# Last layer of a graph network: 256 by 256 buckets, gathers that sum the bf16 parts in PSUM, weights and splits on VectorE, waits by half chunks

## The chip, the cores and the metric

One core of a Trainium2 chip runs the whole program. The metric is device time in microseconds, the median of three runs. Engines are named as in the profile: PE (TensorE's matmuls), PEld (its weight loads), DVE (VectorE), ACT (ScalarE), POOL (GpSimd), SP (SyncE, here the issuer of DMAs). An engine's own instruction queue and sequencer carry a q (SPq, PEldq).

## What is computed

Two graph layers on N = 6250 nodes of F = 32 features with E = 200000 edges (src, dst, a weight e and three attributes each), both with a layer norm before and a residual around them. The first is a chain of three spline convolutions. The second is the one that is changed:

```python
ex1 = e * x[src]
ex2 = e * x[dst]
mi = jnp.zeros_like(x).at[dst].add(ex1)
mo = jnp.zeros_like(x).at[src].add(ex2)
h = jnp.concatenate([mi, mo, x], axis=1)
h = jnp.tanh(h @ W1 + b1)
...
return jnp.tanh(h @ W4 + b4)
```

## The kernel before

The program sorts the edges first (`sort_edges`): once by destination node for the first layer, and once into buckets for the last layer, where a bucket is a pair (block of source nodes, block of target nodes). A count stage adds up, by one-hot matmuls, how many edges each cell of a table gets (L289); a place stage of 196 steps then works out each edge's place (matmuls L744 to L748) and scatters the edges by indirect DMAs of POOL (L765). One side of the tables has ND1 columns for target blocks beside 64 others, COLS = 78 together. Three convolutions follow, `bucket_rows` (which writes the edges' node numbers out as rows, L2231, in 2×NQ = 30 serial steps), then `second_layer`.

In `second_layer` all 200000 edges, padded to whole tiles of 128 per bucket, are walked in tiles. With source blocks of 256 nodes and target blocks of 512 there are 25×13 = 325 buckets and room for NT = 1888 tiles, or 236 chunks of 8 tiles. Node features lie in SBUF as three bf16 parts (`hparts`) that sum to the float32 value. For each tile:

- *rows*: SP broadcasts the edges' node numbers of a chunk to all partitions (two DMAs of 256 KB, L2322); from them DVE makes `hot_d` for the target side (L2367) and ACT makes `hot_s` for the source side by a Square (L2430) and a Relu (L2435): one-hot matrices with nodes on partitions and edges along the row.
- *blocks*: the features of the tile's target block come to `own_d` by a DMA of SP (L2331), those of its source block to `own_s` by a copy of ACT (L2426); both read the block's number from a table by a register load (L117).
- *gather*: PE multiplies one-hots with blocks, 2+4 matmuls per tile whose 96 columns hold the three parts side by side (L2510). DVE sums the three parts (L2396).
- *weights and splits*: POOL multiplies with the edge weights (L2475) and splits the messages into three bf16 parts again (L2480, L2484), 4 tiles at a time.
- *add up*: DVE makes one-hots `hot_e` with edges on partitions (L2404, 512 columns, and L2406, 256), and PE adds the messages to the sums of their blocks, 4+2 times three matmuls of 32 columns (a triplet) at an address from the table (L2527).

Buffers are double. The order of the work is written out by hand, each engine's program with its waits on semaphores: PE gathers two tiles at a time (a pair), AHEAD = 3 pairs ahead of the adding; DVE and PE hand over by pairs, POOL, ACT and SP's blocks by groups of 4 tiles, rows by chunks. SP brings the next group's blocks after the gathers of a group (`s_gat`), and the rows of chunk k+2 when the hots of chunk k are made. ACT loads its four block numbers between Square and copies.

Of the kernel before, what the change touches and what calls it, by code (L numbers as in the profile page):

```python
# [18 lines left out]
P = 128  # L19
# [4 lines left out]
SRC_SB, DST_SB = 256, 512  # L24
SRC_SHIFT, DST_SHIFT = 8, 9
NA, ND = -(-N // SRC_SB), -(-N // DST_SB)
NBUCK = NA * ND
NBLK = ND * DST_SB // P
# [5 lines left out]
def chunks_for(buckets):  # L34
    tiles = (E + (P - 1) * buckets) // P
    step = 2 * CH
    return -(-tiles // step) * 2
# [24 lines left out]
ND1 = ND + 1  # L62
# [91 lines left out]
def program(nc, x, src, dst, attr, wt, stn1_w, stn1_b, stn2_w, stn2_b, stn3_w, stn3_b, stn4_w,  # L154
            stn4_b, conv_w, conv_b, W1, b1, W2, b2, W3, b3, W4, b4, out):
    root = ExitStack()
    with root:
# [38 lines left out]
        g.tab_b = nc.dram_tensor("tab_b", (NQ * P,), I32).ap()  # L196
# [49 lines left out]
        with ExitStack() as c:  # L246
            g.hparts = sb("hparts", [P, NBLK, 3, F], BF16, c)
            g.edges = sb("edges", [P, NT, EDGE_W], F32, c)
            g.table_b = sb("table_b", [1, NQ * P], I32, c)
# [9 lines left out]
def sort_edges(g, c, x, src, dst, attr, wt):  # L259
# [49 lines left out]
    with nc.Block() as block:  # L309
# [56 lines left out]
        def _(dve):  # L366
            st = Steps(dve, s_dve)
            st.add(dve.memset(src_i[:, :], PAD_NODE))
            st.add(dve.memset(dst_i[:, :], ND * DST_SB))
# [74 lines left out]
    block_of = sbt("block_of_tile", [P, NQ], I32)  # L444
# [8 lines left out]
    with nc.Block() as block:  # L453
# [14 lines left out]
        def _(dve):  # L468
# [70 lines left out]
            st.do(dve.scalar_tensor_tensor(count_b[:, :], count_a[:, :], float(16 - ND), count_b[:, :],  # L539
                                           ALU.mult, ALU.add))  # L540
            st.do(dve.tensor_copy(block_of[:, :], count_b[:, :]))
# [38 lines left out]
        def _(sp):  # L580
# [16 lines left out]
            with nc.allow_non_contiguous_dma(reason="small tables"):  # L597
                sp.dma_start(g.tab_b.rearrange("(q p) -> p q", p=P), block_of[:, :]).then_inc(s_tab_in, 16)
# [1614 lines left out]
def bucket_rows(g, c):  # L2213
# [8 lines left out]
    with nc.Block() as block:  # L2222
        @block.sync
        def _(sp):
            sp.dma_start(g.table_b[0:1, :], g.tab_b.rearrange("(o n) -> o n", o=1)).then_inc(s_table, 16)
# [45 lines left out]
def second_layer(g, c, W1, b1, W2, b2, W3, b3, W4, b4, out):  # L2271
# [3 lines left out]
    NJD, NJS = DST_SB // P, SRC_SB // P  # L2275
    SH = CH // 2
    LOOP = NT // SH // 2
    NBS = NA * NJS
    G = 4
    AHEAD = 3  # L2280
# [5 lines left out]
    with ExitStack() as c_ps:  # L2286
        bufs = ExitStack()
        sb1 = lambda n, s, d=F32: g.sb(n, s, d, bufs)
        NG_CH, NPAIR = SH // G, SH // 2
        assert NJS == NG_CH and NJD == NPAIR  # L2290
        rows = sb1("rows3", [P, 2, 2, SH * P], F16)
        hot_d = sb1("hot_d3", [P, 2, NJD, SH * P], BF16)
        hot_s = sb1("hot_s3", [P, 2, NJS, SH * P], BF16)
        hot_e = sb1("hot_e3", [P, 2, G, DST_SB + SRC_SB], BF16)
        got = sb1("got3", [P, 2, G, 2 * F])
        prod, rest = sb1("msg3", [P, 2, G, 2 * F]), sb1("msg_rest3", [P, 2, G, 2 * F])
        low = sb1("msg_low3", [P, 2, G, 2 * F], BF16)
# [3 lines left out]
        own_d = sb1("own_d3", [P, 2, G, NJD * 3 * F], BF16)  # L2301
        own_s = sb1("own_s3", [P, 2, G, NJS * 3 * F], BF16)
        minus = sb1("minus_node3", [P, NJS])
        s_own, s_own_d = sem("s_own_s_blocks3"), [sem(f"s_own_d_blocks3{b}") for b in range(2)]
        s_minus, s_square, s_hot_s = sem("s_minus_node3"), sem("s_square3"), sem("s_hot_s3")

        pg = c_ps.enter_context(nc.psum_tensor("pg3", [P, 512], F32))
        hparts = g.hparts[:, :, :, :].rearrange("p b k f -> p (b k f)")

        MI = P  # L2310
        MO = MI + NBLK * F
        s_row, s_row_free = [sem(f"s_rows3{h}") for h in range(2)], sem("s_rows3_free")
        s_hot, s_gat, s_read = sem("s_hot3"), sem("s_gathered3"), sem("s_gathered3_read")
        s_hote, s_used = sem("s_hot_e3"), sem("s_msg3_used")
        s_prod, s_rest = sem("s_msg3_times_weight"), sem("s_msg3_rest")
        s_low, s_tick = sem("s_msg3_low"), sem("s_pool_turns3")
        with nc.Block() as block:
            @block.sync
            def _(sp):
                def bring_rows(k, half):  # L2320
                    for kind in range(2):
                        sp.dma_start(rows[:, half, kind, :],  # L2322
                                     g.local_rows[kind:kind + 1, ds(k * SH, SH), :].rearrange("o t e -> o (t e)")
                                     .to_broadcast([P, SH * P])).then_inc(s_row[half], 16)
# [374 lines left out]
```

## Time and profile before

| | µs |
|---|---|
| median of three runs | 11384.52 |
| lowest and highest run | 11377.37, 11390.43 |
| span of the profiled execution | 11351.5 |
| PE busy, DVE busy | 8343.0, 7972.5 |
| POOL busy, ACT busy | 6850.3, 4364.6 |
| the last layer's loop, from 8840 to 11291 | 2451 |

The profile is of one execution; its span runs from the first to the last instruction that it recorded. A row of the view by stretches gives, for one stretch of time, the busy time of each engine and how many instructions it ran. A row of the waits names who waited, for whom, for how long in total and how often. A row of groups names line, engine, operation, output and inputs, then the count, the busy time and the mean of one instruction in ns, and the idle time before. In a timeline a row is one instruction, or a run of like ones with a count, with its start and its length; the difference of two starts is the pitch, which can be shorter than one instruction's length.

### The profile page before, as it was taken

The numbers are of one execution on the slowest core, as the hardware profiler recorded it, in microseconds if no ns is written. First come the engines' busy times: TensorE is split into PE (matmuls) and PEld (weight loads), VectorE is DVE, ScalarE is ACT, GpSimd is POOL, SyncE is SP. The second block draws the span as 40 slices with busy tenths as digits, with TensorE's granted clock in tenths as the row PEclk, the third lists the DMA queues.
The fourth block names the chain that finished last, engine by engine and source line by source line (L and its number), as shares of the span: only waits on it lengthen the run. The fifth ranks groups of instructions, "written<-read, shape, count | busy, mean of one in ns | idle before, by whom it ended". The sixth has DMA issues, their size and how long they took to land. (4 is left out here: it accounts for less than half of the span.)

```text
span 11351.5 us, 410865 instructions
## 1 busy us (share of the span) xinstructions
PE 8343.0 (73%) x149059; PEld 7488.9 (66%) x149060; DVE 7972.5 (70%) x18151; ACT 4364.6 (38%) x11249; POOL 6850.3 (60%) x6842
## 2 busy tenths in 40 slices
PE   6666666666574566565679959898987788888888
PEld 6566655555463555555568847777776688888886
DVE  5577777776574444444458848888887788888887
ACT  0010000000352333333346624444444566666665
POOL 0277777777334777777777717777775334343333
PEclk6555555555555787787789969999999777777777
DMA  1033333332102333333332212222221344444432
GB/s 39 15 75 67 68 68 67 67 68 61 23 9 62 112 111 111 111 115 109 115 103 82 77 29 62 62 62 62 62 62 52 111 127 126 127 126 128 126 129 96
DMA packets 825177, 932.53 MB, mean 82 GB/s; under 512 B 336620, under 2 KB 581924, under 8 KB 824590
## 3 DMA queue, kind: packets, MB, share of 16 engines
q1 hardware_dynamic: 641290, 726.84, 22.9%
q0 software_dynamic: 183808, 204.63, 7.2%
q8 instruction: 50, 0.82, 0.0%
q14 instruction: 29, 0.23, 0.0%
HBM read 610.68 MB, written 134.61 MB: 66 GB/s over the span
## 5 line engine op out<-in xcount | busy, mean ns | idle before, releaser
L765 POOL DMA_INDIRECT edges_by_rank<-rank_stage,rank_idx x1568 | 1821.5, 1162 | 505.2 <-issue 475.8
L1427 POOL DMA_INDIRECT c_near_ranked<-h_rows,c_idx x1568 | 1664.9, 1062 | 477.7 <-issue 477.1
L1552 ACT ACTIVATE c_products<-c_pa 125x512 f32<-125x512 f32 x2368 | 1222.6, 603 | 1794.7 <-PE c_pa L1596 1778.7
L1879 POOL DMA_INDIRECT edges_b<-c_send_rows,c_send_idx x1184 | 1310.1, 1106 | 396.1 <-issue 355.0
L1596 PE MATMUL c_pa<-c_near_apart,c_basis 32*125 32x128 f32 x18944 | 744.9, 294 | 1013.5 <-DVE c_near_apart L1515 911.3
L289 PE MATMUL acc_s<-hot_col,hot_row 128*123 128x78 f16 x3136 | 757.0, 410 | 956.2 <-ACT start_table L721 839.9
L2527 PE MATMUL acc_mi_mo<-msg,hot_e 128*128 128x32 bf16 x11328 | 1364.5, 191 | 115.1 <-DVE hot_e L2406 99.8
L1596 PEld LDWEIGHTS c_pa<-c_near_apart,c_basis 32*125 32x125 f32 x18944 | 638.1, 195 | 1132.2 <-issue 1132.2
L289 PEld LDWEIGHTS acc_s<-hot_col,hot_row 128*123 128x123 f16 x3136 | 718.8, 320 | 990.7 <-issue 853.6
L2527 PE MATMUL acc_mi_mo<-msg_rest,hot_e 128*128 128x32 bf16 x11328 | 1338.0, 182 | 0.0
L2527 PE MATMUL acc_mi_mo<-msg_low,hot_e 128*128 128x32 bf16 x11328 | 1336.9, 182 | 0.0
L1607 PE MATMUL c_py<-c_products,c_weights 125*64 125x128 f32 x18944 | 1212.4, 283 | 0.0
L2527 PEld LDWEIGHTS acc_mi_mo<-msg,hot_e 128*128 128x128 bf16 x11328 | 1058.2, 101 | 229.0 <-issue 151.0
L2475 POOL TENSOR_TENSOR msg<-got,edges 128x256 f32<-128x256 f32 x472 | 347.9, 737 | 1425.3 <-DVE got L2396 1425.3
L1607 PEld LDWEIGHTS c_py<-c_products,c_weights 125*64 125x64 f32 x18944 | 1068.9, 141 | 58.0 <-issue 0.2
L2527 PEld LDWEIGHTS acc_mi_mo<-msg_rest,hot_e 128*128 128x128 bf16 x11328 | 1076.9, 104 | 0.0
L2527 PEld LDWEIGHTS acc_mi_mo<-msg_low,hot_e 128*128 128x128 bf16 x11328 | 1024.7, 100 | 0.0
L1497 DVE STREAM_TRANSPOSE c_near<-c_near_runs 128x2048 f32<-128x2048 f32 x74 | 271.4, 3667 | 1068.0 <-DMA c_near_runs<-near_by_rank,c_near_run_idx 1031.0
L744 PE MATMUL pg_s<-start_table,hot_turned 123*128 123x78 f32 x3136 | 1018.2, 446 | 0.0
L2038 ACT ACTIVATE c_products<-c_pa 125x256 f32<-125x256 f32 x2368 | 710.7, 384 | 799.2 <-PE c_pa L2121 799.2
L2404 DVE TENSOR_SCALAR hot_e<-iota,edges 128x512 bf16<-128x512 f16 x1888 | 772.8, 409 | 201.0 <-PE acc_mi_mo L2527 199.3
L2430 ACT ACTIVATE hot_s<-rows,minus_node 128x1024 bf16<-128x1024 f16 x472 | 542.1, 1148 | 937.4 <-PE pg L2510 928.8
(402 smaller groups left out, 21082.3 us busy)
## 6 DMA issues: line engine op xcount, KB each, us to landing
own_d<-hparts SPq DMA_DIRECT2D x1888, 96.0 KB
rows<-local_rows SPq DMA_DIRECT2D x472, 256.0 KB, 3.9
hi_rows_in<-hi_rows SPq DMA_DIRECT2D x392, 256.0 KB
c_dst_rows_in<-dst_rows SPq DMA_DIRECT2D x148, 512.0 KB
near_by_rank<-c_near_ranked SPq DMA_DIRECT2D x98, 768.0 KB
rows_both<-hi_rows SPq DMA_DIRECT2D x196, 196.0 KB
near_h<-c_near_h SPq DMA_DIRECT2D x74, 512.0 KB
c_near<-near_h SPq DMA_DIRECT2D x148, 256.0 KB, 2.7
```

The costliest lines, as they stand in the source:

```text
L289: last = pe.matmul(acc[0:ROWS, bank, at:at + COLS], hot_row[:, half, :, q], hot_col[:, half, :, q], start=False, stop=True, skip_group_che ...
L744: pe.matmul(pg[:, half, bank, at:at + COLS], turned[0:ROWS, half, q * P:(q + 1) * P], table[0:ROWS, half, bank, at:at + COLS], start=True, ...
L765: pool.indirect_dma_start(g.ranked, bass.IndirectOffsetOnAxis(idx[:, r, q:q + 1], 0), stage[:, r, q, :], None, bounds_check=last_rank, oob ...
L1427: pool.indirect_dma_start(near[:, b, q, :], None, g.h1_rows, bass.IndirectOffsetOnAxis(idx[:, b, q:q + 1], 0), bounds_check=last_node, oob ...
L1552: last = act.activation(by_round[:, half, r, rnd], pa[0:K3, r, 0:TR * P].rearrange("p (f e) -> p f e", f=width), ACT.Copy)
L1596: last = pe.matmul(pa[0:K3, r, 0:TR * P].rearrange("p (f j s) -> p f j s", j=TR, s=2)[:, :, j, :], basis[at, q // HALF, q % HALF, :], apar ...
L1607: last = pe.matmul(py[n * width:(n + 1) * width, 0:P], weights[:, f, :], outer[:, half, f, :], start=(f < KP), stop=(f >= width - KP))
L1879: pool.indirect_dma_start(g.edges_b, bass.IndirectOffsetOnAxis(sending.idx[:, n, q:q + 1], 0), sending.rows[:, n, q, :], None, bounds_chec ...
L2038: last = act.activation(by_round[:, half, r, rnd], pa[0:K3, r, 0:TR * P].rearrange("p (e f i) -> p e f i", e=REP, f=F)[:, 0], ACT.Copy)
L2404: dve.tensor_scalar(hot_e[:, gr % 2, q, 0:DST_SB], g.iota16[:, :], g.edges[:, ds(t, 1), 1:2].rearrange("p a b -> p (a b)"), None, ALU.is_e ...
L2430: act.activation(hot_s[:, half, j, :], rows[:, half, 0, :], ACT.Square, bias=minus[:, j:j + 1]).then_inc(s_square, 1)
L2527: last = pe.matmul(acc[:, ds(sb0 * (nj * F) + (j * F + col), F)], hot_e[:, b, q, hot0 + j * P:hot0 + (j + 1) * P], part[:, b, q, side * F: ...
```

## The change

Target blocks become 256 nodes wide like source blocks: 25×25 = 625 buckets, room for 2192 tiles or 274 chunks, ND1 = 27 and COLS = 91 in the tables, NQ = 18. The table of blocks holds offsets that are already multiplied, in pairs. In `second_layer`:

- each part of a block gets its own matmul of 32 columns, and PSUM sums parts and node halves: 2 sides × 6 matmuls per tile; DVE's sum of parts is gone;
- the multiplication with the weight reads PSUM and moves with both splits from POOL to DVE; POOL has no work in the loop;
- the add-up has 2+2 triplets per tile;
- `own_d` blocks are half as wide (48 KB per DMA), and SP issues all 8 of a chunk together, after both gathers of the chunk two before;
- waits are by chunk or half chunk; PE gathers a half chunk and then adds up a half of the chunk before; every engine loads a chunk's table values at once (PE 16, SP and ACT 8 each).

```diff
-SRC_SB, DST_SB = 256, 512
+SRC_SB, DST_SB = 256, 256
...
-ND1 = ND + 1
+ND1 = NBLK * P // DST_SB + 1
...
             @block.sync
...
-                def bring_blocks(n, b):
-                    both = load_values(nc, mybir.EngineType.SP, g.table_b[0:1, ds(n * G, G)], NA * 16 - 1)
-                    for q in range(G):
-                        d = nc.s_assert_within(both[q] & 15, min_val=0, max_val=ND - 1,
...
+                def bring_blocks(i, half):
+                    cols = load_values(nc, mybir.EngineType.SP, g.table_b[0:1, ds(i * (2 * SH) + half * SH, SH), 0],
+                                       (ND - 1) * WIDE)
+                    for q in range(SH):
+                        sp.dma_start(own_d[:, half, q, :],
+                                     hparts[:, ds(cols[q] * 3, 3 * WIDE)]).then_inc(s_own_d[half], 16)
...
+                with sp.Fori(0, TURNS - 1) as i:
+                    for half in range(2):
+                        sp.wait_ge(s_hot, i * 2 + (half + 1))
+                        sp.wait_ge(s_source, i * 2 + (half + 1))
+                        bring_rows(i + 1, half)
+                        sp.wait_ge(s_gat, i * 4 + (half + 1) * 2)
+                        bring_blocks(i + 1, half)
             @block.vector
...
+                def times_weight(i, half, h):
+                    dve.wait_ge(s_gat, i * 4 + (half * 2 + h + 1))
+                    dve.tensor_tensor(prod[:, half, h * Q:(h + 1) * Q, :],
+                                      pg[:, h * Q * 2 * F:(h + 1) * Q * 2 * F].rearrange("p (t f) -> p t f", t=Q),
...
+                def chunk(i, half, first, follows):
+                    if not first:
+                        dve.wait_ge(s_used, i * 2 + (half - 1))
+                    times_weight(i, half, 0)
+                    for q in range(6):
+                        edge_hots(i, half, q)
+                    if follows:
+                        dve.wait_ge(s_row[1 - half], i * 32 + (half + 1) * 32)
+                        for j in range(NJ):
+                            hot = node_hot(1 - half, j)
+                        hot.then_inc(s_hot, 1)
+                    times_weight(i, half, 1)
+                    edge_hots(i, half, 6)
+                    split_rest(i, half)
+                    edge_hots(i, half, 7)
+                    split_low(i, half)
...
-                            dve.tensor_reduce(got[:, gr % 2, pair % 2 * 2:pair % 2 * 2 + 2, :]
...
             @block.scalar
...
+                def sources(i, half):
+
+                    cols = load_values(nc, ACTE, g.table_b[0:1, ds(i * (2 * SH) + half * SH, SH), 1], (NA - 1) * WIDE)
+                    for j in range(NJ):
+                        square(half, j)
+                        for q in range(j * SH // NJ, (j + 1) * SH // NJ):
+                            act.activation(own_s[:, half, q, :], hparts[:, ds(cols[q] * 3, 3 * WIDE)], ACT.Copy)
+                        last = equal(half, j, i * (2 * NJ) + (half * NJ + j + 1))
+                    last.then_inc(s_source, 1)
...
+                        act.wait_ge(s_row[half], i * 32 + 32)
+                        act.wait_ge(s_gat, i * 4 + (half - 1) * 2)
+                        sources(i, half)
-            @block.gpsimd
...
             @block.tensor
...
+                def ready(i, half):
+                    pe.wait_ge(s_hot, i * 2 + (half + 1))
+                    pe.wait_ge(s_source, i * 2 + (half + 1))
+                    pe.wait_ge(s_own_d[half], i * (SH * 16) + SH * 16)
+
+                def gather(i, half, h, waits):
+
+                    if waits:
+                        pe.wait_ge(s_read, i * 4 + (half * 2 + h))
+                    for q in range(h * Q, (h + 1) * Q):
+                        for side, hot, own in ((0, hot_s, own_s), (1, hot_d, own_d)):
+                            at = (q * 2 + side) * F
+                            for n in range(NJ * 3):
+                                last = pe.matmul(pg[:, at:at + F], hot[:, half, n // 3, q * P:(q + 1) * P],
+                                                 own[:, half, q, n * F:(n + 1) * F],
+                                                 start=(n == 0), stop=(n == NJ * 3 - 1))
                     last.then_inc(s_gat, 1)
...
+                def add_up(i, half, h, cols):
+                    for q in range(h * Q, (h + 1) * Q):
+                        for side, col in ((0, MI), (1, MO)):
+                            for j in range(NJ):
                                 for part in (upper(prod), upper(rest), low):
...
+                def chunk(i, half, last):
+
+                    ready(i, half)
+                    cols = blocks_of(last, 1 - half)
+                    for h in range(2):
+                        gather(i, half, h, True)
+                        if h == 0:
+                            pe.wait_ge(s_low, i * 2 + half)
+                        add_up(last, 1 - half, h, cols)
```

How the instructions stand now is seen best on three engines. On PE, in the loop of the last layer, the gather of a pair of tiles stood before the triplets of the pair that is added up (`pg` are the gathered features in PSUM, `acc_mi_mo` the sums, ISA a register instruction):

```order
L2510 MATMUL pg<-own_s,hot_s 128x96 x2
L2510 MATMUL pg<-own_d,hot_d 128x96 x4
L2510 MATMUL pg<-own_s,hot_s 128x96 x2
L2510 MATMUL pg<-own_d,hot_d 128x96 x4
L2518 REGISTER_ALU
L2527 REGISTER_ALU
L2527 ISA
L2527 MATMUL acc_mi_mo<-msg,hot_e 128x32
L2527 MATMUL acc_mi_mo<-msg_rest,hot_e 128x32
L2527 MATMUL acc_mi_mo<-msg_low,hot_e 128x32
```

After the change the chunk begins with the load of its table values, which stands ahead of the first gather:

```order
L2445 REGISTER_ALU
L116 ISA
L116 TENSOR_LOAD table_b
L2452 REGISTER_ALU
L2457 MATMUL pg<-own_s,hot_s 128x32 x6
L2457 MATMUL pg<-own_d,hot_d 128x32 x6
```

Four such pairs of rows make half a chunk's gather of 48 matmuls; 16 triplets follow, each one ISA and three matmuls of 32 columns as before. The load stood between a gather and its triplets before, once per four pairs of tiles.

On SP, at the end of the rows of a chunk and the start of its blocks, before the change:

```order
L2322 ISA
L2322 DMA rows<-local_rows 128x1024
L2322 ISA
L2322 DMA rows<-local_rows 128x1024
L2344 ISA
L117 ISA
L117 TENSOR_LOAD table_b
L2331 REGISTER_ALU
L2331 ISA
L2331 DMA own_d<-hparts 128x384
```

and after it:

```order
L2340 REGISTER_ALU
L2318 ISA
L2318 DMA rows<-local_rows 128x1024
L2318 ISA
L2318 DMA rows<-local_rows 128x1024
L2343 REGISTER_ALU
L116 ISA
L116 TENSOR_LOAD table_b
L2326 ISA
L2326 DMA own_d<-hparts 128x192
```

Each DMA of a block has one register instruction ahead of it where it had two; 8 follow one load, where 4 did. Ahead of the load stands the wait for both gathers of a chunk (L2343), ahead of the rows the waits for the hots.

On ACT, at a chunk's first Square (`hot_s<-rows`) and its copies, before:

```order
L2435 ACTIVATE hot_s<-hot_s,onecol 128x1024
L2430 ACTIVATE hot_s<-rows,minus_node 128x1024
L117 TENSOR_LOAD table_b
L2426 ISA
L2426 ACTIVATE own_s<-hparts 128x192
```

and after:

```order
L2436 ISA
L116 ISA
L116 TENSOR_LOAD table_b
L2411 ACTIVATE hot_s<-rows,minus_node 128x1024
L2425 ISA
L2425 ACTIVATE own_s<-hparts 128x192
```

The load went from behind the Square to ahead of it, and behind the wait for the chunk's rows.

## Rows read from the trace of the kernel before

**Rows 1.** By stretches: length, busy PE, PEld, DVE, ACT, POOL, PEclk, DMA, GB/s.

```profile
8840.00:11291.00 2451.00, 2149.26 (x45312) 1967.11 (x45312) 2128.30 (x5658) 1506.13 (x2829) 964.34 (x1416) 0.76 0.42 126
```

**Rows 2.** The waits in the last layer's loop.

```profile
POOL msg L2475 <- DVE got L2396: 1425.3, 472, 116.7
ACT hot_s L2430 <- PE pg L2510: 928.8, 469, 10.9
DVE hot_e L2404 <- PE acc_mi_mo L2527: 199.3, 387, 1.1
```

**Rows 3.** Groups by line and form, same stretch; what DVE's sum of parts costs.

```profile
L2396 DVE TENSOR_REDUCE got<-pg 128x128 f32<-128x384 f32 x944 | 518.9, 550 | 118.0 <-PE pg L2510 114.7 <-issue 0.2
```

**Rows 4.** Timelines of PE: triplets behind a gather, and a gather of two tiles.

```profile
10003.87 0.19 PE L2527 MATMUL acc_mi_mo<-msg_rest,hot_e 128*128 128x32 bf16 x1
...
10004.46 0.19 PE L2527 MATMUL acc_mi_mo<-msg_low,hot_e 128*128 128x32 bf16 x1
10004.50 0.20 PE L2527 MATMUL acc_mi_mo<-msg,hot_e 128*128 128x32 bf16 x1
...
10004.62 0.21 PE L2527 MATMUL acc_mi_mo<-msg,hot_e 128*128 128x32 bf16 x1
...
10012.93 0.34 PE L2510 MATMUL pg<-own_s,hot_s 128*128 128x96 bf16 x2
...
10013.69 0.18 PE L2527 MATMUL acc_mi_mo<-msg,hot_e 128*128 128x32 bf16 x1
```

**Rows 5.** The line of the table loads, by engine; ns minimum/median/maximum.

```profile
L117 ACTq TENSOR_LOAD <-table_b x471: 304/309/518, 8843.9 to 11278.4; - x157
L117 SPq TENSOR_LOAD <-table_b x471: 295/303/516, 8849.8 to 11273.5; - x157
...
L117 PEldq TENSOR_LOAD <-table_b x236: 587/644/927, 8856.8 to 11281.9; - x118
```

**Rows 6.** Timeline of SP: four blocks, then two rows.

```profile
10004.63 2.54 SPq L2331 DMA_DIRECT2D own_d<-hparts  x4
10009.23 0.87 SPq L2322 DMA_DIRECT2D rows<-local_rows  x2
```

**Rows 7.** The tile of the rows: DVE's hot_d (ns minimum/median/maximum) and landings.

```profile
L2367 DVE TENSOR_SCALAR hot_d<-rows,nodecol x938: 472/829/872, 8843.4 to 11271.6; 128x1024 bf16<-128x1024 f16 x188
...
DMA to landing us min/median/max: 3.0/3.9/5.1
```

**Rows 8.** Timeline of ACT, half a chunk's hots and copies.

```profile
10004.04 1.15 ACT L2430 ACTIVATE hot_s<-rows,minus_node 128x1024 bf16<-128x1024 f16 x1 [2.69 <-PE pg L2510]
10005.10 1.11 ACT L2426 ACTIVATE own_s<-hparts 128x192 bf16 x4
10006.11 1.13 ACT L2435 ACTIVATE hot_s<-hot_s,onecol 128x1024 bf16<-128x1024 bf16 x1
```

**Rows 9.** Timeline of DVE, comparisons of 256 columns while POOL rests.

```profile
10861.14 0.27 DVE L2406 TENSOR_SCALAR hot_e<-iota,edges 128x256 bf16<-128x256 f16 x1
10861.34 0.34 DVE L2404 TENSOR_SCALAR hot_e<-iota,edges 128x512 bf16<-128x512 f16 x1
```

**Rows 10.** Timelines of PE: the count stage, and a step of the place stage.

```profile
199.69 15.67 PE L289 MATMUL acc_s<-hot_col,hot_row 128*123 128x78 f16 x69
...
1405.02 0.30 PE L746 MATMUL pg_s<-hot_col,same_hi 128*128 128x64 f16 x1
1405.14 0.21 PE L748 MATMUL pg_s<-hot_col,same_a 128*128 128x14 f16 x1
1405.18 0.48 PE L744 MATMUL pg_s<-start_table,hot_turned 123*128 123x78 f32 x1
```

**Rows 11.** Groups by line, 600 to 2300: the place stage's scatters.

```profile
L765 POOL DMA_INDIRECT edges_by_rank<-rank_stage,rank_idx x1155 | 1349.0, 1168 | 351.8 <-issue 350.3 <-DVEq L702 0.9 <-ACT rank_stage L726 0.6
```

**Rows 12.** The line that writes out the transposed rows.

```profile
L2231 SPq DMA_DIRECT2D local_rows<-rows x30: 320/332/343, 8783.2 to 8827.2; - x30
```

More of the change, by code:

```diff
@@ L35, in chunks_for @@
     tiles = (E + (P - 1) * buckets) // P
-    step = 2 * CH
-    return -(-tiles // step) * 2
+    return -(-tiles // CH)
 NCHK_B = chunks_for(NBUCK)
@@ L2308, in second_layer @@
         hparts = g.hparts[:, :, :, :].rearrange("p b k f -> p (b k f)")
[L2310 to L2316, printed above, removed]
+        MI, MO = 0, NBLK * F
@@ L2413, in _, with edge_hots @@
-                with dve.Fori(0, LOOP - 1) as i:
-                    two_chunks(i, True)
-                two_chunks(LOOP - 1, False)
+                def edge_hots(i, half, q):
+                    for side, column in ((0, 1), (1, 0)):
+                        dve.tensor_scalar(hot_e[:, half, q, side, :], g.iota16[:, :],
+                                          g.edges[:, ds(i * (2 * SH) + (half * SH + q), 1), column:column + 1]
+                                          .rearrange("p a b -> p (a b)"), None, ALU.is_equal)
@@ L2421, in _ @@
             def _(act):
-                def take_blocks(n, b):
-                    both = load_values(nc, ACTE, g.table_b[0:1, ds(n * G, G)], NA * 16 - 1)
-                    for q in range(G):
-                        a = both[q] >> 4
-                        last = act.activation(own_s[:, b, q, :], hparts[:, ds(a * (NJS * 3 * F), NJS * 3 * F)], ACT.Copy)
-                    last.then_inc(s_own, 1)
                 def square(half, j):
@@ L2487, in _ @@
+                act.wait_ge(s_minus, 1)
+                for half in range(2):
+                    act.wait_ge(s_row[half], 32)
+                    sources(0, half)
+                with act.Fori(1, TURNS) as i:
+                    for half in range(2):
+                        act.wait_ge(s_row[half], i * 32 + 32)
+                        act.wait_ge(s_gat, i * 4 + (half - 1) * 2)
+                        sources(i, half)
             @block.tensor
@@ new lines, in chunk @@
+                def chunk(i, half, last):
[6 more added lines that the diff above has]
+                        add_up(last, 1 - half, h, cols)
+                ready(0, 0)
+                for h in range(2):
+                    gather(0, 0, h, h > 0)
+                chunk(0, 1, 0)
@@ L2550, in second_layer @@
+                with pe.Fori(1, TURNS) as i:
+                    chunk(i, 0, i - 1)
+                    chunk(i, 1, i)
+                cols = blocks_of(TURNS - 1, 1)
+                pe.wait_ge(s_low, NC)
+                for h in range(2):
+                    add_up(TURNS - 1, 1, h, cols)
         bufs.close()
```

255 lines of the change are left out of this document (69 added, 186 removed).

## The prediction

> **What bounds the kernel now.** Read first the busy time by stretches, to find the stretch that the edit lives in. The last layer's loop takes 2451 µs [rows 1]; the loop runs 236 chunks, so 10.39 µs per chunk. PE is busy 2149 µs and DVE 2128 µs of it, ACT 1506, POOL 964. Read then the waits of that stretch [rows 2]: POOL waits 1425 µs for DVE's sums and ACT 929 µs for PE's gathers, so both follow; DVE waits only 199 µs for PE. PE and DVE bound the loop together: DVE is busy 2128/236 = 9.0 µs per chunk. Part of that is POOL's doing: a hot_d comparison takes 472 ns at best and 829 in the median [rows 7], and the short form belongs to moments when POOL does nothing. Outside the loop only the tables that grow with the number of target blocks matter.
>
> **DVE and POOL after the change.** POOL leaves the loop, so its three operations and its stretching go. DVE loses four sums of 550 ns [rows 3] and gets, per chunk, sixteen comparisons of 256 columns (pitch 0.20 µs, from one start to the next [rows 9]), two of hot_d (0.47 each), two weight products of 256 columns and two splits of 512. Products and splits have no row on DVE. Their nearest is the sum: it reads 384 float32 columns of PSUM in 550 ns [rows 3], 1.43 ns each, so 0.37 and 0.73 µs; I bound them by half of that and by a third on top. Sum 16×0.20 + 2×0.47 + 2×0.37 + 2×0.73 = 6.3 µs, between 5.2 and 7.1.
>
> **PE.** Per tile it issues as many pairs of weight load and matmul as before: by the code 6+18 become 12+12; the 236 chunks become 274. Two prices matter. First, pairs of 32 columns follow each other at 27 ns: 22 steps from 10003.87 to 10004.46 [rows 4]. Second, where the register work of a triplet (one register instruction, three matmuls at a run-time address) sets the pace, triplets start 0.12 µs apart (10004.50, 10004.62) [rows 4]. The gathers of two tiles, 12 matmuls of 96 columns, took from 10012.93 to 10013.69, 0.76 µs [rows 4], so four tiles 1.52; as 48 matmuls of 32 columns four tiles take 48×0.026 = 1.25: a small gain. The 16 triplets of a half chunk take 16×0.080 = 1.3 µs where the sequencer is ahead, 2.0 where it isn't. It gets ahead while gathers stream: nearly 8 triplets at 80 ns are seen behind a gather of 0.8 µs, so behind one of 1.25 I let a half chunk hold PE for 1.2 to 1.5. The load of 16 table values has no row: PE's 8 values take 644 ns, 4 values elsewhere 309 [rows 5], so 84 ns for each further value and 1.3 in all; bounds 0.65 (no growth) and 1.3, taken 1.2, near the slope. PE alone: 0.3 (waits) + 1.2 + 2×1.25 + 2×1.5 = 7.0 µs per chunk, between 5.9 and 8.2.
>
> Here a page speaks against the change. The rows show a pair with a weight load of 128 columns every 27 ns [rows 4]. The Trainium skill, TensorE: Matmul & The Clock Gate, section LDWEIGHTS (loading the stationary operand), gives a load the time of its columns at 1.2 per ns, 107 ns for these, and its next section measures about twice that speed for the fast load: 53 ns, an estimate from that page. By that rule the 52608 pairs of the new loop would need 2790 µs, by the rows' 27 ns 1420. The trace disagrees with the page at half of its figure, so the rule enters as a rival only.
>
> **The ring that I expect to decide.** In the new code three engines hang on each other, each in order, and the order of SP's queue closes a ring over three chunks. SP brings the target blocks of chunk k+2 once the gather of chunk k is done, and only behind them in its queue the rows of chunk k+3; ACT makes its hots from these rows and copies its source blocks; PE gathers chunk k+3 when both are there. The legs:
> - SP, blocks: its load of 8 values, 0.7 (309 ns for 4 values [rows 5] doubled, with its register instruction), and 8 issues. Four took 2.54 µs with 0.49 for the last, a pitch of 0.685 [rows 6]; of two register instructions one goes, 0.06 less: 8×0.625 = 5.0. Together 5.7, between 5.5 and 6.2.
> - Rows: two issues 0.87 [rows 6], then 3.9 to land [rows 7]: 4.8. Landings go from 3.0 to 5.1, so 3.9 to 6.0. What SP waits for ahead of these rows (both hots of chunk k+1) is met by then.
> - ACT: its load, 0.7, now ahead of the Square; then twice Square to copies 1.06, four copies 1.01, Relu about 1.08 [rows 8]: 6.3. Together 7.0, between 6.7 and 7.3.
> - PE: waits 0.4, load 1.2, gather of a half 1.25, 16 triplets of the chunk before 1.2, second half 1.25: 5.3, between 4.4 and 6.2. The second half's wait for DVE's first product is covered by those triplets (0.4 against 1.2).
> - Four hand-overs between engines at about 0.1 (an allowance): 0.4.
>
> Sum 23.2 µs per three chunks, **7.75 µs per chunk**; ends 20.7/3 = 6.9 and 26.3/3 = 8.8 if all err one way. The engines alone would need less: ACT 7.0, SP 0.7+5.0+0.87 and its waits 6.9, PE 7.0, DVE 6.3. So none binds alone, and ACT's load and SP's issues lie on the path, where neither was before.
>
> Loop: 274×7.75 = 2124, plus 24 for filling and draining (an allowance of three chunks, the length of the ring) = 2148 µs, against 2451: −303.
>
> **Outside the loop.** The count stage is PE alone: 69 matmuls of 78 columns in 15.67 µs, 227 ns each [rows 10]. Now they have 91. There a 64-column matmul takes 0.12 and a 14-column one 0.04 (starts 1405.02, 1405.14, 1405.18) [rows 10], 1.6 ns per column: 1568 matmuls × 13 × 1.6 ns = 33 µs; bounds 16 (half of it) and 59 (227/78 = 2.9 ns per column). The place stage runs 196 steps on POOL's scatters, in the rows busy 1349 µs and idle 351.8, of which 350.3 is their own issue [rows 11]: POOL waits for nobody. DVE and PE get, by the wider tables, some 0.3 and 0.8 µs more per step of 11.8 and hide behind it; without that cover at most 0.9×196 = 170. The transposed rows go out in 30 serial steps, 8783.2 to 8827.2 [rows 12], 1.5 each; 36 now, +9. Loading 16% more edges and the like: +4. Sum +46.
>
> Net −303+46 = −257. The profiled span is 11351.5, the median of the runs 33 above it; taken off the median, 11384.5−257 = **11127 µs**. The main case alone, with 7.25 to 8.25 per chunk: 10990 to 11265.
>
> **Rivals.**
> - *The ring doesn't close* (rows land early, SP runs ahead) and the engines' own 7.0 binds: 274×7.0+24 = 1942, so 11384.5−509+46 = 10922. For: landings of 3.0 occur. Against: all legs would have to lie at their low ends. 0.14.
> - *PE's sequencer becomes the bound: slower.* If it can't get ahead behind gathers of 48 and a triplet costs 0.17 µs, a chunk takes 0.3+1.3+2.5+32×0.17 = 9.5, less 0.3 of the load beside the stream: 9.2. Then 274×9.2+24 = 2545, 11384.5+94+46 = 11525. It decides from 274×P+24 = 2405, P = 8.7. For: 0.12 is what register work costs at its shortest. Against: nearly 8 triplets at 80 ns behind a shorter gather. 0.10.
> - *Weight loads bind.* The loop grows with its pairs, 45312 to 52608: 2451×1.161 = 2846, 11826. Against: the 27 ns pitch [rows 4]. 0.02. (It is the page's rule above.)
> - *It doesn't do what it says*: DVE is relieved, but the ring stands at 26 µs, 8.7 per chunk, and 16% more chunks eat the gain: about 11388. 0.03.
> - *The place stage loses its cover*, +170 on the main case: 11297. For: PE and DVE hand work to each other there. Against: POOL waits for neither [rows 11]. 0.06.
>
> **Numbers.** A measurement of this kernel can tell about 0.2% (23 µs) from no change. Main case 0.65; with the first rival and the last, faster 0.85; same 0.03; slower 0.12. The range 10900 to 11330 takes in those three and leaves out the slower ones.
>
> **What would show it.** In the changed profile: a loop near 2150 µs; POOL idle in it; ACT's Square waiting for rows, PE's first gather of a chunk for ACT's blocks, SP for PE's gathers; blocks issued 0.62 apart; a PE load of 1.2; hot_d at 0.47. The forecast is wrong if PE waits on its own issue alone, if triplets start 0.15 or more apart throughout, if rows land after more than 5 µs, or if the stages before 8720 grow by over 60.

## The result: 11339.99 µs, a gain of 45 where 257 were forecast

The changed kernel takes 11339.99 µs (median of 5 runs, 11325.75 to 11343.51) against 11384.52: ratio 0.996, 95% interval 0.9948 to 0.9972. On a second chip, 11 runs gave 0.9979 (0.997 to 0.9988). It is faster, by a sixth of what was forecast, and the median lies 10 µs above the range.

In the profile (span 11324.0, before 11351.5) the last layer went from 2450 µs, first gather to last add-up (8840.4 to 11290.8), to 2400 (8862.3 to 11262.6). That is −50 where −303 was forecast. The chunk takes 8.74 µs: ACT's first Square starts at 8855.96, that of the last chunk, 273 chunks later, at 11243.09. The loop begins 22 µs later, where +46 was forecast for what stands ahead of it.

The last layer's stretch of the changed kernel, the same columns as [rows 1]:

```profile
8840.00:11291.00 2451.00, 1678.30 (x52676) 1626.59 (x52675) 1619.74 (x6039) 1727.40 (x3296) 0.00 (x0) 0.69 0.37 103
```

PE fell from 2149 to 1678 and DVE from 2128 to 1620, POOL is idle as announced, and still the time hardly moved: PE, DVE and ACT now have about a third of the stretch free each. Who they wait for stands in the waits, 8850 to 11250, against [rows 2]:

```profile
DVE msg L2364 <- PE pg L2457: 780.9, 273, 9.0
...
PE pg L2457 <- issue: 746.3, 272, 17.7
ACT hot_s L2411 <- issue: 646.4, 264, 17.5
```

DVE waits for PE's gathers; PE and ACT wait for "issue", their own sequencers, once per chunk. The page puts these waits down to the sequencers because a table load stands behind each wait and is the last thing before the work. What the sequencers did then stands in the line of the table loads (ns minimum/median/maximum), against [rows 5]:

```profile
L116 SPq TENSOR_LOAD <-table_b x274: 1662/1666/1899, 8850.5 to 11238.4; - x137
L116 ACTq TENSOR_LOAD <-table_b x274: 1714/1813/1941, 8854.0 to 11241.2; - x137
L116 PEldq TENSOR_LOAD <-table_b x273: 1102/1156/1292, 8870.3 to 11249.6; - x137
```

SP's 8 values take 1.67 µs and ACT's 1.81, where the forecast had 0.7 for each. PE's 16 take 1.16, as forecast. The difference between them is the layout: the table now holds pairs, PE reads both of a pair, SP and ACT one of the two, so their words lie 8 bytes apart. (That this is the cause is shown by the runs below, not by these rows.)

The ring can be followed through one turn. SP's timeline, blocks of one chunk and the rows behind them:

```profile
10004.37 5.02 SPq L2326 DMA_DIRECT2D own_d<-hparts  x8
10009.71 0.87 SPq L2318 DMA_DIRECT2D rows<-local_rows  x2
```

ACT's, on the chunk of these rows, its first Square and its last Relu:

```profile
10015.81 1.15 ACT L2411 ACTIVATE hot_s<-rows,minus_node 128x1024 bf16<-128x1024 f16 x1 [2.04 <-issue]
...
10020.96 1.13 ACT L2416 ACTIVATE hot_s<-hot_s,onecol 128x1024 bf16<-128x1024 bf16 x1
```

PE's, the first matmul behind the gather that released SP, and the same chunk's first gather and the first matmul behind its second:

```profile
10002.29 0.19 PE L2471 MATMUL acc_mi_mo<-msg,hot_e 128*128 128x32 bf16 x1
...
10023.66 0.31 PE L2457 MATMUL pg<-own_s,hot_s 128*128 128x32 bf16 x6 [2.15 <-issue]
...
10027.86 0.18 PE L2471 MATMUL acc_mi_mo<-msg,hot_e 128*128 128x32 bf16 x1
```

From 10002.29 to 10027.86 it is 25.6 µs for three chunks. Between the gather's end and the first block lie 2 µs, SP's load; between 10013.87, where ACT's load begins, and the Square another 1.9, that load; ahead of 10023.66 PE's 1.16. Averaged over 204 chunks in the middle of the loop, from starts and ends in the trace:

| leg of the ring | forecast | measured |
|---|---|---|
| gather's end to SP | 0.4 (all hand-overs) | 0.16 |
| SP: load, first issue, eight blocks | 5.7 | 6.80 = 1.67 + 0.12 + 5.01 |
| rows: SP's wait, issue, landing | 4.8 | 4.93 |
| ACT: load, hots and copies | 7.0 | 8.15 = 1.81 + 0.05 + 6.29 |
| PE: waits, load, gather, triplets, gather | 5.3 | 6.01 = 0.31 + 1.16 + 0.16 + 4.38 |
| sum, per three chunks | 23.2 | 26.05 |

In the same 204 chunks SP's load begins 0.16 behind the gather's end on the mean, ACT's 0.20 behind the landing of the rows and PE's 0.31 behind ACT's Relu. Each leg starts when the one before it ends: the ring is closed.

### The profile page after: what moved, and what is told of

Its sections match the earlier page's. It is cut to its first block and busy times, and to the rows that moved or that the text cites. A ratio compares the mean times of both kernels' runs of the same rounds, so it can differ in the third digit from the quotient of the medians.

```text
span 11324.0 us, 413420 instructions
## 1 busy us (share of the span) xinstructions
PE 7898.4 (70%) x156361; PEld 7182.9 (63%) x156362; DVE 7526.6 (66%) x18528; ACT 4596.4 (41%) x11707; POOL 5888.5 (52%) x5426
## 5 line engine op out<-in xcount | busy, mean ns | idle before, releaser
L288 PE MATMUL acc_s<-hot_col,hot_row 128*123 128x91 f16 x3136 | 761.6, 410 | 936.0 <-ACT start_table L721 822.6
L2457 PE MATMUL pg<-own_s,hot_s 128*128 128x32 bf16 x13152 | 704.1, 186 | 753.3 <-issue 748.3
L744 PE MATMUL pg_s<-start_table,hot_turned 123*128 123x91 f32 x3136 | 1050.1, 454 | 0.0
L2457 PEld LDWEIGHTS pg<-own_s,hot_s 128*128 128x128 bf16 x13152 | 514.1, 103 | 781.1 <-issue 780.3
L2471 PE MATMUL acc_mi_mo<-msg,hot_e 128*128 128x32 bf16 x8768 | 952.5, 192 | 1.3 <-DVE msg_low L2376 1.3
L2471 PE MATMUL acc_mi_mo<-msg_rest,hot_e 128*128 128x32 bf16 x8768 | 953.1, 184 | 0.0
L2471 PE MATMUL acc_mi_mo<-msg_low,hot_e 128*128 128x32 bf16 x8768 | 952.9, 184 | 0.0
L2358 DVE TENSOR_SCALAR hot_e<-iota,edges 128x256 bf16<-128x256 f16 x4384 | 924.5, 278 | 0.0
L2411 ACT ACTIVATE hot_s<-rows,minus_node 128x1024 bf16<-128x1024 f16 x548 | 625.1, 1141 | 679.1 <-issue 646.4
L2471 PEld LDWEIGHTS acc_mi_mo<-msg_rest,hot_e 128*128 128x128 bf16 x8768 | 837.9, 106 | 0.0
```

Source lines behind the costliest of these rows:

```text
L288: last = pe.matmul(acc[0:ROWS, bank, at:at + COLS], hot_row[:, half, :, q], hot_col[:, half, :, q], start=False, stop=True, skip_group_che ...
L744: pe.matmul(pg[:, half, bank, at:at + COLS], turned[0:ROWS, half, q * P:(q + 1) * P], table[0:ROWS, half, bank, at:at + COLS], start=True, ...
L2358: dve.tensor_scalar(hot_e[:, half, q, side, :], g.iota16[:, :], g.edges[:, ds(i * (2 * SH) + (half * SH + q), 1), column:column + 1] .rear ...
L2457: last = pe.matmul(pg[:, at:at + F], hot[:, half, n // 3, q * P:(q + 1) * P], own[:, half, q, n * F:(n + 1) * F], start=(n == 0), stop=(n ...
L2471: last = pe.matmul(acc[:, ds(cols[q * 2 + side] + (col + j * F), F)], hot_e[:, half, q, side, j * P:(j + 1) * P], part[:, half, q, side * ...
```

## The experiments

Three theories were put to them. Theory 1: the ring holds, and its two loads of spaced words were mis-sized. Theory 2: 8 values cost SP and ACT 1.7 however they lie. Theory 3: there is no ring; ACT alone, 8.15 and some waiting, sets the pace. A chunk's time below is measured as above, first Square to last; ratios are to the kernel before on the same chip.

**The yardstick**, the changed kernel beside the later runs. 

> The changed kernel again, as the yardstick for the others on this chip: ratio to the kernel before 0.996, 8.7 us per chunk, loads of 1.67 on SP and 1.81 on ACT.

Measured: 0.9979 (0.997 to 0.9988), 8.72 µs per chunk.

**Packed loads on both engines.** DVE copies the two columns of the table apart once, ahead of the loop.

```diff
+            for k in range(2):
+                st.do(dve.tensor_copy(g.planes[0:1, k, :], g.table_b[0:1, :, k]))
...
-                    cols = load_values(nc, mybir.EngineType.SP, g.table_b[0:1, ds(i * (2 * SH) + half * SH, SH), 0],
+                    cols = load_values(nc, mybir.EngineType.SP, g.planes[0:1, 0, ds(i * (2 * SH) + half * SH, SH)],
                                        (ND - 1) * WIDE)
```

and the same on ACT with plane 1. 

> The changed kernel, with the block numbers also laid out as two packed rows, from which SP and ACT load their 8 values; PE loads its 16 as before. Theory 1 (the ring over three chunks holds, and was mis-sized by the loads that pick every second word, 1.67 on SP and 1.81 on ACT): packed loads of 8 cost about 0.65 each, the ring of 26.05 shrinks by 1.02 and 1.16 to 23.9, 7.95 per chunk instead of 8.69, so 200 us less than the changed kernel: near 11130. Theory 2 (8 values cost SP and ACT that much however they lie): loads stay at 1.7 and 1.8, time near 11335. Theory 3 (no ring; ACT alone sets the pace, 8.15 of work and about 0.5 of waiting): ACT's turn falls to 7.5, near 11010.

Measured: 11113.68, ratio 0.9783 (0.9766 to 0.9799), 7.94 per chunk. The line of the loads:

```profile
L116 SPq TENSOR_LOAD <-table_planes x267: 521/524/539, 8902.5 to 10999.7; - x134
...
L116 ACTq TENSOR_LOAD <-table_planes x266: 544/554/672, 8904.0 to 10994.4; - x133
```

1.67 became 0.52 and 1.81 became 0.55: the layout alone costs more than two thirds of the load. Theory 2 falls. Ring: 26.05 − 1.15 − 1.26 = 23.6, 7.9 per chunk, and 7.94 was measured; 0.78 × 274 = 214 µs had gone into gaps of four bytes. Theory 3 wanted 7.5.

**On SP alone, on ACT alone.**

> Packed load on SP alone, ACT as in the changed kernel. Theory 1 (ring): 26.05 - 1.02 = 25.03, 8.34 per chunk, 95 us less: near 11240. Theory 2 (layout does not matter): near 11335. Theory 3 (ACT alone): no change, near 11335.

> Packed load on ACT alone, SP as in the changed kernel. Theory 1 (ring): 26.05 - 1.16 = 24.9, 8.30 per chunk, 107 us less: near 11230; together with the run on SP alone the two gains add up to that of both. Theory 2: near 11335. Theory 3 (ACT alone): ACT falls to 7.5 and SP's own turn of 8.15 to 8.3 takes over, 110 to 150 less.

Measured: SP alone 0.9885 (0.9869 to 0.9902), 8.33 per chunk; ACT alone 0.991 (0.9894 to 0.9927), 8.46. SP's load was not ACT's, and yet the chunk became 0.4 shorter: Theory 3 falls. SP alone came out as worked from the ring (8.34; with the 0.52 that the load then took, 8.30). ACT alone gave 0.26 × 274 = 71 of its 107 µs, two thirds: the ring was short enough there that SP's own turn became the bound. SP's waits in that kernel, which were 187.1 µs with both packed:

```profile
SPq L116 <- PE pg L2461: 7.7, 24, 0.8
```

SP almost never waits for PE any more. Its turn (1.67 + 0.12 + 5.01 + 0.46 + 0.87 and the loop's registers) was expected at 8.15 to 8.3 and is 8.4. So the two gains do not add up one by one; together they give more than their sum.

**All 16 values, as they lie.** SP and ACT load the pairs and use every second value.

```diff
-                    cols = load_values(nc, mybir.EngineType.SP, g.table_b[0:1, ds(i * (2 * SH) + half * SH, SH), 0],
-                                       (ND - 1) * WIDE)
+                    cols = load_values(nc, mybir.EngineType.SP, g.table_b[0:1, ds(i * (2 * SH) + half * SH, SH), :]
+                                       .rearrange("o t k -> o (t k)"), (ND - 1) * WIDE)[0::2]
```

> The changed kernel, but SP and ACT load all 16 values of a chunk as they lie (pairs, one behind the other) and use every second one. If it is the step of two words that costs, 16 values in a row cost about 1.1 as on PE, less than 8 with gaps: ring 26.05 - 0.57 - 0.70 = 24.8, 8.26 per chunk, 115 us under the changed kernel, ratio to before 0.986. If the price goes by the number of values (0.21 each on SP), 16 cost 3.3 and the ring 29.4: 9.8 per chunk, 300 us slower, ratio 1.023.

Measured: 0.9852 (0.9836 to 0.9869), 8.28 per chunk.

```profile
L116 SPq TENSOR_LOAD <-table_b x242: 967/977/997, 8915.7 to 10893.4; - x121
L116 ACTq TENSOR_LOAD <-table_b x242: 1006/1074/1181, 8918.9 to 10896.7; - x121
```

Twice the values in 0.98 instead of 1.67 µs, from the same tile: it is the step between words that makes them dear, neither their number nor the tile. Per value, SP pays 0.21 with gaps and 0.06 without.

**Rows issued early.** SP issues the rows of chunk k+3 after two of the eight blocks of chunk k+2.

```diff
+                        if then is not None and q == 1:
+                            then()
...
+                        def rows_next():
+                            sp.wait_ge(s_hot, i * 2 + (half + 2))
+                            sp.wait_ge(s_source, i * 2 + (half + 2))
+                            bring_rows(i + 1 + half, 1 - half)
```

> The loads as in the changed kernel; only SP's order differs: the rows of chunk k+3 are issued after two of the eight blocks of chunk k+2, as soon as the hots of chunk k+1 are made. Theory 1 (the ring is closed by SP's order): rows go out some 4 us earlier, the ring opens, and the engines' own turns remain, ACT 8.15 and SP 8.15 to 8.3: about 8.25 per chunk, 120 us less, near 11215; ACT no longer waits for rows. Theory 2 says nothing here. Theory 3 (ACT alone, its waiting not due to SP's order): near 11335. If rows and blocks disturb each other, landings over 5 us and a slower kernel.

Measured: 0.9912 (0.9896 to 0.9929), 8.42 per chunk: 0.30 × 274 = 82 of the 120 µs, two thirds of the gain. SP's load now starts 1.57 after the gather's end instead of 0.16, so SP is late, and its own turn of 8.4 is the bound.

**Rows issued by POOL**, which is idle; loads as slow as in the changed kernel.

```diff
-                        bring_rows(i + 1, half)
...
+            @block.gpsimd
+            def _(pool):
...
+                        pool.wait_ge(s_hot, i * 2 + (half + 1))
+                        pool.wait_ge(s_source, i * 2 + (half + 1))
+                        bring_rows(i + 1, half)
```

> The changed kernel with its slow loads; the rows are issued by POOL, which is idle, instead of by SP behind the blocks. Nothing else. The ring over three chunks is cut; what remains is ACT's turn (1.81 + 6.29 and hand-overs, 8.2), SP's 7.3, a ring over two chunks through the blocks (0.16 + 1.67 + 0.12 + 5.01, landing 1.8, PE 6.0: 14.8/2 = 7.4): 8.2 to 8.3 per chunk, 120 us under the changed kernel, ratio 0.986. If SP's order has no part in it: 8.69 and 0.997.

Measured: 11076.67, 0.9715 (0.9699 to 0.9732), 7.71 per chunk, more than twice the gain expected. With the same loads and the same work on ACT, PE and DVE, moving two issues out of SP's queue takes 1.0 µs off each chunk. Not all of that is the ring, for SP's turn of 8.4 also loses the two issues, 0.87. The run before this one left SP its work, changed its order alone and took 0.30 off: together the two show that SP's order closed the ring and that SP's turn was the next bound. ACT's turn, expected at 8.2, is not 8.2. Its timeline, last Relu and next Square:

```profile
10009.30 1.13 ACT L2406 ACTIVATE hot_s<-hot_s,onecol 128x1024 bf16<-128x1024 bf16 x1
10011.60 1.15 ACT L2401 ACTIVATE hot_s<-rows,minus_node 128x1024 bf16<-128x1024 f16 x1 [1.16 <-issue]
```

The Square starts 1.16 behind the Relu's end, though the load takes 1.72 (median). Over 204 chunks the rows have landed 1.6 before the load; ACT's last wait is for PE's gather of the chunk two before, the load begins 0.17 behind that gather's end, and this is 0.39 before the Relu ends. In the changed kernel the wait for the rows stood between them, and nothing covered the load.

**Everything at once.** Packed loads, rows early on SP, ACT's load ahead of its waits, PE's load between the first gather and its triplets.

```diff
                     ready(i, half)
-                    cols = blocks_of(last, 1 - half)
                     for h in range(2):
                         gather(i, half, h, True)
                         if h == 0:
+                            cols = blocks_of(last, 1 - half)
```

> Packed loads on SP and ACT, rows issued early on SP, ACT's load ahead of its waits, PE's load behind the first half's gather instead of ahead of it. Theory 1 (the ring opens, the engines' own turns remain): SP 0.52 for its load, 0.12, eight blocks and two rows 6.20, 0.37 at the turn's end, 7.2 us; ACT 0.55 and 6.29 and hand-overs, 7.0; PE about 6.3. So 7.2 to 7.3 per chunk against 7.94 with packed loads alone, 190 us below that kernel: ratio to before 0.962. Rival: PE loses its lead behind the gather, triplets go from 0.10 to 0.125 and PE's turn to 7.2 or more, 7.5 per chunk: ratio 0.968. Rival: rows beside blocks land late, no gain over packed loads: 0.978.

Measured: 0.9726 (0.9711 to 0.9741), 7.67: nearer to its first rival than to 7.2. Behind the load, from the first triplet of a half chunk to the next gather, it takes 2.03 instead of the changed kernel's 1.66. And with rows by POOL instead, PE's load ahead of its waits:

> Packed loads, rows by POOL, ACT's load and PE's load ahead of their waits. Ring cut; ACT 7.0, blocks' ring 12.5/2 = 6.2, PE 1.1 + 0.2 + 4.4 + 1.6 and hand-overs, 7.2 to 7.5, which would make PE the bound: 7.3 per chunk, 380 us under the changed kernel, ratio 0.964, below the kernel with rows early (7.67, 0.973). Rival: POOL's issue takes long or its rows land late, 7.7 or more.

Measured: 0.9723 (0.9706 to 0.9739), 7.74. Three different ways of opening the ring, with fast or slow loads, end at 7.7. The last one's PE timeline, last triplet of a chunk and first gather of the next:

```profile
10001.77 0.18 PE L2484 MATMUL acc_mi_mo<-msg_low,hot_e 128*128 128x32 bf16 x1
10003.90 0.34 PE L2470 MATMUL pg<-own_s,hot_s 128*128 128x32 bf16 x6 [1.96 <-issue]
```

PE stands still for 1.96 µs here, 1.73 per chunk on the mean, on its own issue; its load is 1.17 of that.

**PE without its loads.** PE reads its 16 values once, ahead of the loop. The kernel leaves out the load of every chunk, so its messages go to wrong blocks; it is for timing alone.

```diff
-                    cols = blocks_of(last, 1 - half)
+                    cols = once
```

> As the kernel with packed loads and rows by POOL, but PE reads its 16 table values once ahead of the loop and uses them for every chunk: the loads of PE are left out, so the messages are added to the wrong blocks; register instructions and matmuls stay as many. If PE's turn (load 1.1 to 1.2, gathers 2.5, triplets 3.2, waits and loop 0.8: 7.7) is what remained in the three kernels that opened the ring (7.67, 7.71, 7.74 per chunk), PE falls to 6.5 and ACT's 7.0 takes over: 7.05 per chunk, 190 us less, ratio to before 0.956. If something else holds 7.7 (rows, ACT's buffers, blocks): no change, 0.972.

Measured: 10661.41, 0.9367 (0.9351 to 0.9382), 6.28 per chunk. The expectation was wrong on two counts. The triplets' register instructions went too: the trace has 64 of them at the triplets' line, against 8768 in the kernel with PE's loads, so none is left inside the loop. A triplet then starts 0.077 behind the one before. So this prices load and register work together. And ACT's load vanished wholly under its Relu; its engine runs without a gap:

```profile
10006.11 1.13 ACT L2405 ACTIVATE hot_s<-rows,minus_node 128x1024 bf16<-128x1024 f16 x1
...
10009.20 1.13 ACT L2405 ACTIVATE hot_s<-rows,minus_node 128x1024 bf16<-128x1024 f16 x1
```

Two Squares 3.09 apart: 6.2 per chunk is ACT's floor. What held 7.7 was PE's sequencer, its load and its register work together.

**PE's load in four pieces**, after 12 and after 30 of the 48 matmuls of each gather, first on the kernel with rows by POOL, then on the changed kernel alone.

```diff
+                            if then is not None and (q - h * Q, side) in ((0, 1), (2, 0)):
+                                then((q - h * Q) // 2)
```

> Packed loads, rows by POOL (7.74 per chunk), with PE's load of 16 values cut into four of 4 values, placed after 12 and after 30 of the 48 matmuls of each gather, where matmuls already issued can cover them. If PE's load in one piece costs what it does because PE stands still under it and its sequencer then has no lead for the triplets, pieces of 0.3 are hidden behind the 12 or so pairs that PE was seen to run ahead, and the chunk falls toward the 6.28 of the kernel without PE loads: 6.5 to 6.9, ratio to before 0.942 to 0.952. If the sequencer's own total is the bound (loads 1.2 whatever their place), 7.4 to 7.7: 0.968 to 0.972.

Measured: 10951.38, **0.963** (0.9613 to 0.9647), 7.29 per chunk: the fastest kernel here with all of the work, 3.7% under the kernel before. It falls between the two cases. A piece of 4 values:

```profile
L116 PEldq TENSOR_LOAD <-table_b x824: 329/335/532, 8904.8 to 10399.9; - x165
```

Four of them are 1.34, more than one of 1.16. From first to last start, a gather with two of them takes 1.69 in the first half of a chunk and 1.61 in the second, 1.23 and 1.25 without: of each 0.335 about 0.13 is hidden behind matmuls that were issued ahead, the rest is not.

> The changed kernel with PE's load cut into the same four pieces and nothing else; SP's and ACT's loads stay slow and the ring stays closed. The ring loses PE's 1.16 and 0.1 and the half chunk's triplets shrink from 1.60 toward 1.28: 26.05 - 1.3 to 1.6 = 24.6, 8.2 per chunk, 130 us under the changed kernel, ratio 0.986. If PE's load lies beside other work: 0.997.

Measured: 0.9942 (0.9924 to 0.996), 8.60: 0.12 to 0.14 off the chunk, a quarter of the expected. Both gathers of PE's leg hold pieces. Between ACT's Relu and PE's first matmul the wait shrinks from 1.63 to 0.27, but the gathers take 0.42 and 0.37 longer and the triplets 0.08. PE's leg goes from 6.01 to 5.52, 0.49 less, which is 0.16 per chunk in a ring of three.

**Splits back on POOL.** The subtractions of `msg_rest` and `msg_low` move to POOL, all else as in the changed kernel.

```diff
-                    split_rest(i, half)
...
+                        pool.tensor_tensor(rest[:, half, :, :], prod[:, half, :, :], upper(prod)[:, half, :, :],
```

> The changed kernel with both splits (msg_rest, msg_low) back on POOL, in pieces of 512 columns; weights stay on DVE. Theory 1 (the ring through SP, ACT and PE decides; DVE has 2.5 us to spare per chunk): no change against the changed kernel, within 25 us, although POOL stretches some comparisons to twice their time. Rival (what moved from POOL to DVE decides the pace): 100 us or more slower, back over the kernel before.

Measured: 0.999 (0.998 to 0.9999), 8.77 per chunk: the loop 0.05 longer per chunk than the yardstick's. POOL takes 1152 and 1039 ns for the two splits where DVE took 681 and 680. That is 11 µs more between the medians, within the 25 expected: where the splits run decides nothing at this pace, DVE has more than 2 µs to spare.

**The wide tables alone**, on the kernel before.

```diff
-ND1 = ND + 1
+ND1 = 27
```

> The kernel before with ND1 = 27 instead of 14 and nothing else: the tables of the sort 91 columns wide, buckets as before. As the prediction had it: the count stage 33 us longer, the place stage hidden: ratio 1.003. As the two traces suggest: the count stage unchanged (224 ns per matmul at either width), the place stage 0 to 22 us longer: ratio 1.000 to 1.002.

Measured: 1.0041 (1.0027 to 1.0054), 44 µs between the medians: about the 46 that the prediction had, but by luck: it came out of another stage than it had. The scatters of the place stage, 600 to 2300, against [rows 11]:

```profile
L765 POOL DMA_INDIRECT edges_by_rank<-rank_stage,rank_idx x1122 | 1359.5, 1212 | 341.8 <-issue 340.8 <-DVEq L702 0.6 <-ACT rank_stage L726 0.3
```

POOL still waits for little but its own issue, and each scatter takes 1212 ns instead of 1168. All 1716 scatters together take 70 µs longer in this profile, and the last one ends 71 later (this execution is 10 µs above its kernel's median). In the changed kernel the mean here is 1179, the scatters take 22 longer in all, and the last one ends 22 later. In the profiles of three other kernels with the wide tables it is 27, 39 and 48.

## Why the prediction was wrong

**Right.** The ring through SP's queue, ACT and PE bounds the loop: shown by the starts of the legs in the trace, by the run that changed SP's order alone, and by packed loads, which shorten the chunk by a third of what they save, on SP alone and on both engines. POOL idle, hot_d at its short form (479 ns in the median, 829 before), eight blocks in 5.01 against 5.0 (0.64 apart), rows 4.9 against 4.8, ACT's hots and copies 6.29 against 6.3, PE's load 1.16 against 1.2. DVE is busy 1620/274 = 5.9 µs per chunk against 6.3.

**The step that failed** is the first term of two legs: "its load of 8 values, 0.7 (309 ns for 4 values doubled)" on SP, and on ACT "its load, 0.7". The price was taken from loads of adjacent words [rows 5], while the diff says that the table is now in pairs and both engines take one column of it. Measured 1.67 and 1.81, where adjacent words cost 0.52 and 0.55; the ring is longer by 0.97 + 1.11 = 2.1 of the 2.85 by which it missed, which is 0.69 per chunk and 190 µs in 274 chunks. The legs' upper bounds had allowed 0.5 and 0.3. Shown by the packed loads, on each engine alone, and by the 16 values in a row.

**The second** is the PE leg: the 16 triplets between the two gathers were given 1.2 because the sequencer should be ahead behind 48 matmuls. They take 1.60, 0.10 per triplet: on the mean the first eight start 0.08 apart and the rest 0.125, so the lead is gone after half of them. The prediction's own rows had both prices, and eight of each make 1.6. With the 0.19 of the last matmul's own length, which the forecast left out, and small remainders the leg is 0.7 longer, 64 µs. The same error stands in "PE alone 7.0": three kernels with the ring open stopped at 7.7, and taking load and register work away brought 6.28, which is ACT's floor.

**The terms outside the loop.** The count stage was given +33 and cost nothing: 20 matmuls of 91 columns take what those of 78 did [rows 10].

```profile
299.63 4.67 PE L288 MATMUL acc_s<-hot_col,hot_row 128*123 128x91 f16 x20
```

Less the last one's length of some 0.41, 4.26/19 is 0.224 apart; before, (15.67 − 0.41)/68 is 0.224 too. The granted clock was 0.50 there before and 1.00 here, but the run with the wide tables alone had 0.50 and the same 20 matmuls of 91 columns in the same time:

```profile
299.62 4.67 PE L289 MATMUL acc_s<-hot_col,hot_row 128*123 128x91 f16 x20
```

The price per column came from matmuls with 128 weight columns; here there are 123, and the pitch does not follow what streams past. The Trainium skill, TensorE: Matmul & The Clock Gate, section Weight-path perf modes, has the fast weight load only for exactly 128 weights, which would make the load the slow half of this pair. No run here varies that number, so why the pitch stays at 0.224 is open. The place stage was given 0 because POOL waits for nobody, and cost 22 in the changed kernel's profile and 71 in that of the run above, whose median is 44 longer. That POOL waits for nobody is still true; what grew is the scatter itself. In the profile before, the 164 scatters longer than 1.7 µs lie for 0.90 µs each under DVE's comparisons L659 and for 0.87 under those of L282; the 995 shorter than 1.02 µs for 0.001 or less under either. With the wide tables alone 269 are longer than 1.7. The Trainium skill, SBUF — State Buffer, section SBUF: two separate sides, says that DVE can lock POOL out of the port through which POOL writes descriptors. The trace agrees in so far as long scatters lie under DVE's comparisons; that these hold the port is not shown by any run here, nor why the wider tables put more scatters there. The 30 serial steps became 36 and take 52 µs instead of 44, +8 where +9 was forecast:

```profile
L2231 SPq DMA_DIRECT2D local_rows<-rows x36: 319/332/343, 8795.6 to 8847.9; - x36
```

**The rivals.** "It doesn't do what it says" was nearest, with its 8.7 per chunk and 11388: it had the ring at 26 and no reason why. PE's sequencer was no bound in the changed kernel, but is one behind the ring and SP's turn. The forecast's sign against itself, "PE waits on its own issue alone", is what the changed profile prints, and it misleads: PE's load begins 0.31 behind ACT's Relu, so ACT released it. Weight loads are no bound: 48 pairs in 1.26 µs, 26 ns each. That again contradicts the 53 ns that the prediction worked out from the Trainium skill, TensorE: Matmul & The Clock Gate, sections LDWEIGHTS (loading the stationary operand) and Weight-path perf modes. The main case's own range, to 8.25 per chunk, ended short of the measured 8.74 because it held no doubt about a price that had no row of its own layout.

## What to carry to other kernels

When a change relieves the two busiest engines and the time stays, look for the ring: follow one chunk from release to release, add its legs, and divide by the chunks that lie in it. A register load on the path of such a ring costs by how its words lie, so keep what one engine loads adjacent, and place the load where its engine still has work issued. When a profile says "issue", look at what released the instruction that was being issued. Take a price only from a row with the same layout, not only the same operation.

## What the runs showed of the hardware that was not expected

- A register load from SBUF cost SP 0.52 for 8 adjacent words, 0.98 for 16, and 1.67 for 8 words 8 bytes apart; ACT 0.55, 1.07 and 1.81; PE 0.335 for 4, 1.16 for 16.
- ACT began a register load while its last activation still ran, where the wait ahead of the load was met by then: with rows by POOL a load of 1.72 began 0.39 before the Relu's end on the mean. In the changed kernel the wait for the rows ended later, and the load lay bare.
- PE's sequencer got some matmuls ahead, not a whole gather: a load behind all 48 matmuls (everything at once) began when 36 or 37 of them had started, and of a 0.335 load in the middle of 48 about 0.13 was covered.
- The early stages ran at 1.2 GHz in the profile before (granted 0.50) and at 2.4 GHz in the profile after (1.00), and the count stage's matmuls stood 0.224 µs apart in both. The granted clock in 40 slices, in tenths of full speed, before:

```profile
PEclk6555555555555787787789969999999777777777
```

and after:

```profile
PEclk9999999999996887887889979999999666677666
```
